# Block 0's third layer by seven products, v later in the rounds, first weights requested by progress, and another order of the last products

## The diff under test

Block 0's third layer takes the path of the other blocks: `plain2` goes, and `product2` reads its weights from areas in which VectorE and ScalarE form them (`w2_raw`, `w2_t1`, `w2_x`, `w2_t3`, `w2_cast`), the first of them during the last products of layer two. The rounds no longer all hold one v unit: rounds 0 and 1 have none, rounds 6 and 7 two, and the weights of the projections are requested in a matching order. Layer one's raw weights from group 3 on are requested only when TensorE has done a given number of units. Block 1's first projection weights go into their staging tiles after a product of block 0's third layer instead of after the sixth or the eighth plain output. In the last block product 2 moves from the second place to the last, and the outputs leave in another order.

```diff
-F2_ORDER = [1, 2, 5, 6, 7, 4, 3]
+F2_ORDERS = [[1, 2, 5, 6, 7, 4, 3]] * (NB - 1) + [[1, 5, 6, 7, 4, 3, 2]]
+OUTPUTS = [["c11", "c22", "c21", "c12"]] * (NB - 1) + [["c22", "c21", "c12", "c11"]]
...
-ROUND = "f q f k f v".split()
+ROUNDS = ["f q f k f".split()] * 2 + ["f q f k f v".split()] * 4 + ["f q f v k f v".split(), "f q v f k f v".split()]
...
-WP_ORDER = [("qk", 0), ("v", 0), ("v", 1), ("qk", 1), ("qk", 2), ("qk", 3), ("qk", 4), ("v", 2), ("v", 3),
-            ("qk", 5), ("qk", 6), ("qk", 7)]
-WP_CASTS = {-1: 3, 0: 4, 1: 5, 2: 6, 3: 7, 4: 10, 5: 11, 6: 12, 7: 12}
+WP_ORDER = [("qk", 0), ("qk", 1), ("v", 0), ("v", 1), ("qk", 2), ("qk", 3), ("qk", 4), ("qk", 5), ("qk", 6),
+            ("v", 2), ("v", 3), ("qk", 7)]
+WP_CASTS = {-1: 2, 0: 3, 1: 5, 2: 6, 3: 7, 4: 8, 5: 9, 6: 12, 7: 12}
...
             for g in range(8):
+                if g >= 3:
+
+                    e.wait_ge(p_f0, [5, 9, 12, 15, 19][g - 3])
                 load(("a", g), dk0a.ap()[g])
                 load(("b", g), dk0b.ap()[g])
...
                 elif b:
-                    e.wait_ge(p_pl, 8 if n % 2 else 6)
+                    m = [1, 5, 2, 4][n]
+                    e.wait_ge(p_w, f2_done(0, 1, m))
+                    e.wait_ge(v_h2, 4 if n >= 2 else 3)
...
             for n in range(8):
-                if n == 6:
+                if n == 1:
+                    for i in range(2):
+                        store_w2(2, i)
+                        store_w2(1, i)
+                if n == 2:
+                    for i in range(2):
+                        store_w2(3, i)
                     load_stage(1, 0)
                     load_stage(1, 2)
+                    load_stage(1, 1)
...
+                    if b == 0:
+                        if kc % 8 == 0 and c == 0:
+                            if m == 1:
+                                e.wait_ge(v_b2, 1)
+                            else:
+                                e.wait_ge({2: v_b2, 5: v_t1w, 6: a_t2w, 7: v_t3w, 4: a_t4w, 3: v_r22w}[m],
+                                          i + (2 if m == 2 else 1))
+                        if m in (7, 4, 3):
+                            w = ring_tile(("k2", {7: 1, 4: 2, 3: 3}[m], i))[:].bitcast(F8)
                         else:
-                            ring_wait(e, key)
-                    w = ring_tile(key)[:].bitcast(F8)
+                            w = quad(h1, {1: "s2", 2: "a21", 5: "s3", 6: "s4"}[m])[:, i * 2048:(i + 1) * 2048].bitcast(F8)
...
-                if b == 0:
-                    for n in range(8):
-                        for k in OP_BEFORE0.get(n, []):
-                            outproj(0, k)
-                        plain2(n)
-                    outproj(0, 7)
-                else:
-                    for k in range(14):
-                        for n in OP_BEFORE.get(k, []):
-                            outproj(b, n)
-                        product2(b, k % 2, F2_ORDER[k // 2])
+                for k in range(14):
+                    for n in OP_BEFORE[b].get(k, []):
+                        outproj(b, n)
+                    product2(b, k % 2, F2_ORDERS[b][k // 2])
...
-                if b == 1 and k == 0:
-                    e.wait_ge(s_w2, 16 * 6)
...
+            def w2_cast(which, i):
+                if which == 2:
+                    w, s, bias, scale = quad(h1, "s4")[:, i * 2048:(i + 1) * 2048].bitcast(U8), a_t2w, 3.0, -2.0
+                else:
+                    w, s, bias, scale = ring_tile(("k2", 2, i))[:], a_t4w, -4.0, 2.0
+                e.wait_ge(v_x4w, i + 1)
+                e.activation(w.bitcast(F8), w, AF.Copy, bias=bias, scale=scale, saturate=False).then_inc(s, 1)
...
+                    if b == 0 and 1 <= k < 5:
+                        w2_cast(2 if k < 3 else 4, (k - 1) % 2)
...
+            def w2_raw(qi, i, area, m):
+
                 e.wait_ge(p_w, f1_done(0, 7, m))
...
+            def w2_t1(i):
+
+                r11, r12 = ring_tile(("k2", 0, i))[:], ring_tile(("k2", 1, i))[:]
+                ring_wait(e, ("k2", 1, i))
+                e.wait_ge(v_b2, 1)
+                or2(r12)
+                mark(e.tensor_tensor(r11.bitcast(U16), r12.bitcast(U16), r11.bitcast(U16), op=ALU.subtract))
+                settle()
+                e.wait_ge(p_w, f1_done(0, 7, 7))
+                e.tensor_scalar(quad(h1, "s3")[:, i * 2048:(i + 1) * 2048].bitcast(U32), r11.bitcast(U32), 6, None,
+                                op0=ALU.logical_shift_left).then_inc(v_t1w, 1)
...
-                    for g in {0: (0, 1), 2: (2,), 3: (3,), 4: (4,), 6: (5,), 7: (6,)}.get(r, ()):
-                        h1_sums(b, g)
+                    if r != 5:
+                        h1_sums(b, [0, 1, 2, 3, 4, 0, 5, 6][r])
...
-                    if b and 51 <= t < 54:
+                    if 51 <= t < 54:
                         h2_sums(t - 51, b)
-                    if b == 0 and t in (51, 53):
-                        w2_conv((t - 51) // 2)
+                    if b == 0 and t == 52:
+                        w2_raw(0, 0, "s2", 6)
+                        w2_raw(0, 1, "s2", 6).then_inc(v_b2, 1)
+                    if b == 0 and t == 54:
+                        w2_raw(2, 0, "a21", 5).then_inc(v_b2, 1)
+                        w2_t1(0)
+                    if b == 0 and t == 55:
+                        w2_t1(1)
                 combine(b, wg(b, 7), 3, 0, f1_done(b, 7, 3))
                 if b == 0:
-                    w2_conv(2)
-                    w2_conv(3)
-                    for n in range(8):
-                        if n < 2:
-                            w2_sums(n)
-                        finish(0, n)
...
+                    w2_raw(2, 1, "a21", 5).then_inc(v_b2, 1)
                     h2_sums(3, b)
...
+                    w2_x(0)
+                    w2_x(1)
+                    w2_t3(0)
+                    w2_t3(1)
```

More of the change, by code:

```diff
@@ L139, in build_nc @@
     s_w2 = sem("dma_w2_store")
-    s_w2a = sem("dma_w2_T1_store")
+    s_w2a = sem("dma_w2_T3_store")
+    s_w2b = sem("dma_w2_T4_store")
     s_Q = [sem(f"dma_Q{i}") for i in range(4)]
@@ L171, in build_nc @@
     a_t4 = sem("act_T4")
-    a_w2 = sem("act_w2")
+    a_t2w = sem("act_w2_T2")
+    a_t4w = sem("act_w2_T4")
     d_s2 = sem("dve_s2")
@@ L193, in build_nc @@
     v_c22 = sem("dve_block0_B22")
-    v_w2 = sem("dve_w2_sums")
-    v_w2c = sem("dve_w2_signs")
+    v_b2 = sem("dve_w2_raw")
+    v_t1w = sem("dve_w2_T1")
+    v_x4w = sem("dve_w2_X4")
+    v_t3w = sem("dve_w2_T3")
+    v_r22w = sem("dve_w2_B22")
     v_rope = sem("dve_rope")
@@ L209, in wg @@
     def wg(b, g):
-        return g if b == 0 else 8 + 10 * (b - 1) + g
+        return 10 * b + g
     def wg2(b, c):
-        return 8 + 10 * (b - 1) + 8 + c
+        return 10 * b + 8 + c
     def f1_done(b, g, m):
@@ L218, in f2_done @@
     def f2_done(b, c, m):
-        return 7 * wg2(b, 0) + 2 * F2_ORDER.index(m) + c + 1
+        return 7 * wg2(b, 0) + 2 * F2_ORDERS[b].index(m) + c + 1
     ring = {}
@@ L244, in build_nc @@
                 ring_seq.append(("f1", b, g, m))
-        for m in F2_ORDER:
+        for m in F2_ORDERS[b]:
             for i in range(2):
@@ L304, in phase_a @@
     def phase_a():
-        f = 0
+        f = v = 0
         for r in range(-1, 8):
-            for kind in ROUND if r >= 0 else ["f"] * FIRST_F:
-                yield kind, r, f if kind == "f" else r
+            for kind in ROUNDS[r] if r >= 0 else ["f"] * FIRST_F:
+                yield kind, r, f if kind == "f" else v if kind == "v" else r
                 f += kind == "f"
+                v += kind == "v"
     def x3_tile(g):
@@ L353, in ring_key_free @@
             qi, i = key[1:]
-            return [(s_w2a, 16 * 2)] if qi == 1 else [(v_w2, 2)]
+            if qi == 0:
+                return [(v_x4w, i + 1)]
+            if qi == 1:
+                return [(p_w, f2_done(0, 1, 7)), (s_w2a, 16 * 2)]
+            if qi == 2:
+                return [(p_w, f2_done(0, 1, 4)), (s_w2b, 16 * 2)]
+            return [(p_w, f2_done(0, 1, 3))]
         if kind == "d":
@@ L464, in _ @@
                             load_seq(base + 8 + [0, 2, 3, 4, 0, 5, 6, 7][r])
-                        if r == 3:
-                            if b >= 2:
-                                load_q(b, "v", 2)
+                        if b >= 2 and r < 6 or 4 <= r < 6:
+                            load_q(b, "qk", r + 2)
+                        if r == 5:
+                            load_q(b, "v", 2)
                             load_q(b, "v", 3)
-                        if b >= 2 and r < 6 or 3 <= r < 6:
-                            load_q(b, "qk", r + 2)
                     for j in range(4):
@@ L497, in _ @@
                 if b == 0:
-                    for n in range(4):
-                        load_seq(n)
-                    for n in range(4, 8):
+                    for n in range(8):
                         load_seq(n)
@@ L587, in store_w2 @@
                 if w == 0:
```

(181 more changed lines are left out.)

54 lines of the change are left out of this document (15 added, 39 removed).

## What the kernel has to compute

```python
xn = layernorm(x)                                  # x: 8 x 2048 x 1024, float32
# attention: q, k, v projections of xn, rope on q and k, 16 heads of 64,
# causal window of 250 positions, softmax, output projection
s = attn(xn, in_proj_w, out_proj_w)
# feed-forward, weights of booleans read as +1 and -1
h = relu(s0 * concat([xn, -xn]) @ sign(k0)) * 2    # 2048 -> 4096
h = relu(s1 * h @ sign(k1)) * 2                    # 4096 -> 4096
g = silu(s2 * h @ sign(k2))                        # 4096 -> 1024
return x + s * g
```

## The kernel as it stood

| | |
|---|---|
| median of 3 runs (lowest to highest) | 1536.97 us (1530.83 to 1550.17) |
| profiled execution, time and span | 1535.36 us, 1533.8 us |
| TensorE busy | 1494.6 us (97%) |
| VectorE, ScalarE busy | 816.6 us (53%), 539.1 us (35%) |
| chain that ended last | PE 91%, DMA 6%, DVE 1%, issue 1%, ACT 1% |
| 0 to 45 us: TensorE busy, share of DMA | 26.50 us, 0.95 |
| 45 to 90 us: TensorE busy, share of DMA | 39.36 us, 0.98 |
| 335 to 410 us: TensorE busy | 75.00 us |
| 410 to 465 us: TensorE busy | 52.13 us |

### Its profile

How to read it: one execution, slowest core, us unless ns; L and a number is a source line. 1 busy time by engine, 2 the same in 40 slices (tenths; PEclk the granted TensorE clock), 3 DMA queues, 4 the chain that set the end, 5 groups by cost and what they waited for, 6 DMA issues and landing times.

```text
span 1533.8 us, 30985 instructions; the slowest of 8 cores (1522.6 to 1533.8 us)
## 1 busy us (share of the span) xinstructions
PE 1494.6 (97%) x11152; PEld 1017.8 (66%) x11152; DVE 816.6 (53%) x1908; ACT 539.1 (35%) x1002; POOL 89.5 (6%) x164
## 2 busy tenths in 40 slices
PE   5899999999999999999999999999999999999998
PEld 2346888884444688888444488888644458888853
DVE  4688677645145645555246664455434664545434
ACT  4445656534143333431122243333102233334211
POOL 2110010011210000000010000000000000000000
PEclk9999999999999999999999999999999999999999
DMA  9985977896883587867472286788555337766742
GB/s 287 311 272 162 220 196 213 203 221 182 272 296 125 162 198 197 189 172 202 147 232 84 96 236 175 191 195 181 167 195 162 122 126 173 175 171 175 191 139 80
DMA packets 182773, 287.47 MB, mean 187 GB/s; under 512 B 121312, under 2 KB 121440, under 8 KB 180064
## 3 DMA queue, kind: packets, MB, share of 16 engines
q1 hardware_dynamic: 163712, 207.88, 50.6%
q0 software_dynamic: 18912, 77.61, 16.3%
HBM read 217.29 MB, written 41.94 MB: 169 GB/s over the span
## 4 chain that ended last, share of the span: by engine, by line
PE 91%; DMA 6%; DVE 1%; issue 1%; ACT 1%; DVEq 0%; SPq 0%; POOL 0%; ACTq 0%; POOLq 0%
PE ps L840 49%; PE ps L725 12%; PE ps L884 9%; PE ps L747 7%; PE ps L925 4%; PE ps L909 4%; PE ps L760 3%; DMA ringF<-k 2%; PE ps L776 2%; PE ps L796 1%; DMA w0s<-ringF 1%; DMA ringF<-k0b 1%; DMA stage<-wp 1%; DMA xb<-x 0%; DVE ringF L1182 0%
## 5 line engine op out<-in xcount | busy, mean ns | idle before, releaser
L840 PE MATMUL ps<-h,ringF 128*128 128x256 f16 x6368 | 707.1, 273 | 0.2
L840 PEld LDWEIGHTS ps<-h,ringF 128*128 128x128 fp8e4 x6368 | 617.3, 98 | 84.2 <-issue 10.5
L725 PE MATMUL ps<-xn,ringF 128*128 128x512 f16 x1024 | 240.1, 383 | 7.7 <-DVE ringF L1178 4.8
L1016 ACT ACTIVATE P<-T,mng 128x384 f16<-128x384 f32 (+2 forms) x256 | 149.3, 584 | 145.1 <-DVE mng L1349 145.0
L725 PEld LDWEIGHTS ps<-xn,ringF 128*128 128x128 fp8e4 x1024 | 100.7, 98 | 131.1 <-issue 12.6
L1002 ACT ACTIVATE h<-ps,small 128x512 f16<-128x512 f32 x128 | 87.9, 688 | 223.9 <-PE ps L725 223.9
L884 PE MATMUL ps<-ringF,h 128*128 128x512 fp8e4 x672 | 149.4, 379 | 0.0
L1349 DVE CUSTOM_DVE_ANT_0 T<-ps,mask 128x384 f32<-128x384 f32 (+2 forms) x256 | 124.3, 528 | 40.1 <-PE ps L776 39.6
L747 PE MATMUL ps<-xn,ringP 128*128 128x512 f16 x512 | 121.8, 381 | 5.6 <-DVE qT L1275 2.9
L884 PEld LDWEIGHTS ps<-ringF,h 128*128 128x128 f16 x672 | 65.7, 98 | 78.7
L747 PEld LDWEIGHTS ps<-xn,ringP 128*128 128x128 bf16 x512 | 50.2, 98 | 67.7 <-issue 8.7
(11 more groups left out here) (107 smaller groups left out, 1195.6 us busy)
## 6 DMA issues: line engine op xcount, KB each, us to landing
ringF<-k SPq DMA_DIRECT2D x130, 512.0 KB, 4.5
ringF<-w1s SPq DMA_DIRECT2D x96, 512.0 KB, 4.0
stage<-wp POOLq DMA_DIRECT2D x20, 1024.0 KB, 15.4
ringP<-wps SPq DMA_DIRECT2D x40, 512.0 KB, 5.6
ringF<-w0s SPq DMA_DIRECT2D x24, 512.0 KB, 7.2
ringF<-w2s SPq DMA_DIRECT2D x24, 512.0 KB, 4.1
wps<-ringP POOLq DMA_DIRECT2D x16, 512.0 KB, 8.9
w1s<-ringF POOLq DMA_DIRECT2D x16, 512.0 KB, 4.8
```

Source lines behind the costliest of these rows:

```text
L725: ins = e.matmul(ps[bk][:], w[:, col:col + 128], xn[:, kc * 512:kc * 512 + 512], start=kc == 0, stop=kc == 7)
L840: ins = e.matmul(ps[bk][:, fc * 256:fc * 256 + 256], w[:, col:col + 128], a[:, kc * 256:kc * 256 + 256], start=fresh and fc == 0 and kc == ...
L1016: e.activation(dst, src, AF.Exp, bias=mng[:, col:col + 1], scale=-1.0, accum_out=sums[:, col:col + 1]).then_inc(a_exp, 1)
```

## On the chip

New time over old: 0.9957, so close to no change.

The changed kernel takes 1531.01 us against 1537.4 us (medians of 20 runs each). The ratio is 0.9957 with a 95% interval of 0.9939 to 0.9974, that is 6.6 us faster (0.0043 x 1537.4) where 14.2 us had been summed up. The ratio leaves out executions in which one die of the chip ran at a lower clock and longer, so it is not the quotient of the two medians.

The account below looks back on a forecast made before the run. The prediction took TensorE as the bound in block 0's third layer. Gains of 6.9 (products), 4 (first stage), 2.5 (block 1 start) and 0.8 us (end) summed to 14.2 us, giving 1523 us, between 1513 and 1534.

Parts of the forecast that it names:

- Seven products instead of eight: Block 0's third layer: 224 matmuls suffice, 32 fall away, 6.9 us gained if the combined weights are ready in time.
- The first stage: Block 0's first stage: late v and held-back first-layer loads free transfers for q/k weights; 4 of 10.4 us counted.
- 10.4 us of waits: TensorE's listed waits in block 0's first stage, on first-layer weights, rope and a q/k cast; 4 us counted as gain.
- 4.8 us on first-layer weights: TensorE's wait on first-layer weights in block 0's first stage, one part of the 10.4 us.
- on rope: TensorE's wait of 2.9 us on rope in block 0's first stage, one part of the 10.4 us.
- wait of 2.7 us on a cast of q/k weights: TensorE's wait on a cast of q/k weights in block 0's first stage, one part of the 10.4 us.
- The other half of the step: Block 0's first stage: holding back first-layer loads frees transfers for q/k weights; shares the 4 us with moving v.
- The start of block 1: TensorE's 2.9 us wait on ScalarE's eviction there shrinks because the next weights are requested earlier; 2.5 us counted.
- The last block: At the end the last product feeds the silu straight from PSUM, without VectorE's 0.69 us combination; 0.8 us with handover.
- The rival that was named for a slower kernel: Lumped weight sums hold product 6 some 12 us, tighter first rounds cost 8 us more: 1550 us; no separate chance given.
- its other half: Rival's part on block 0's first stage: the tighter first rounds cost 8 us more in rope.

## Review

### Why the prediction was half right

**Seven products instead of eight: right.** 6.9 us were expected from 32 matmuls fewer at 0.215 us, and block 0's third layer went from 69.1 to 62.4 us, 6.7 us. The weight sums were ready in time: the products wait for nothing in the trace. This is the cause of the measured gain. With the products and the earlier staging for block 1 that comes with them, and nothing else of the change, the kernel was 7.4 us faster (ratio 0.9952, 0.9931 to 0.9974); the whole change came to 6.6 us, so no gain from its other parts is to be seen. The staging was not run by itself.

**The first stage: wrong in sign, and the main reason for the missing time.** The step was that moving v out of the first rounds and holding back first-layer loads would free transfers for the q and k weights, and that 4 us of the 10.4 us of waits would go. This is the step of the prediction that failed: the waits stayed (11.0 us on the core that is now slowest), and the stage ended 1.8 us later (127.9 to 129.8 us, medians of the cores). The size of 1.8 us is rough, since three kernels with the same first stage ended it at 127.9, 127.2 and 126.6 us; the sign is not, since the three kernels with v late ended it at 129.8 to 133.5 us. The waits were read as work that stood in the way; they were the place where v had been almost free. And 3.2 of the 4.8 us on first-layer weights lie at 21 us, ahead of the first round, where a move of v cannot reach; every core had them before and after. Up to about 78 us transfers set the pace. Windows of the changed kernel on its slowest core (us, busy us of PE, PEld, DVE, ACT and POOL, granted clock, DMA share, GB/s):

```profile
40.00:60.00 20.00, 17.92 (x76) 7.59 (x75) 12.20 (x21) 8.81 (x8) 2.38 (x4) 0.91 0.98 311
60.00:78.00 18.00, 14.15 (x58) 5.81 (x57) 13.54 (x27) 6.40 (x8) 1.60 (x3) 0.91 0.98 315
78.00:133.00 55.00, 53.85 (x251) 24.05 (x249) 43.73 (x82) 23.35 (x27) 5.31 (x10) 1.00 0.62 209
```

DMA is busy for 0.98 of the time up to 78 us while TensorE stands for 5.9 us of 38; from then on TensorE is the bound (53.85 of 55 us) and the transfers are not. VectorE passes the pace on, as its timeline on that core shows:

```profile
70.12 0.69 DVE L1184 TENSOR_SCALAR ringF<-ringF 128x1024 uint32<-128x1024 uint32 x1 [3.35 <-DMA ringF<-k0b]
...
74.80 0.72 DVE L1272 STREAM_SHUFFLE swp<-ps 128x512 f32<-128x512 f32 x1
...
76.80 0.69 DVE L1277 TENSOR_TENSOR qT<-rtr,swp 128x512 bf16<-128x512 f32 x1
```

It waits 3.35 us for raw first-layer weights, converts them, forms sums of the first layer, and only then takes up the rope of round 2, whose end at 77.5 us lets TensorE start round 3's q at 77.74 us. A wait named "on rope" is thus a wait on a transfer, one step back. In the kernel before, a core reached the same q at 77.8 us with three v units done; this one had done one. The lines of that core, VectorE first, then TensorE:

```profile
70.14 0.69 DVE L1182 TENSOR_SCALAR ringF<-ringF 128x1024 uint32<-128x1024 uint32 x1 [3.21 <-DMA ringF<-k0b]
...
76.80 0.69 DVE L1275 TENSOR_TENSOR qT<-rtr,swp 128x512 bf16<-128x512 f32 x1
```

```profile
77.83 1.89 PE L747 MATMUL ps<-xn,ringP 128*128 128x512 f16 x8 [2.75 <-ACT ringP L993]
```

This is the wait of 2.7 us on a cast of q/k weights that the prediction counted. The rope that the same q needs ended at 77.49 us, behind the transfer shown, so without the cast the q could have started only some 0.2 us sooner. The two units left over came later, when TensorE has no spare time, at 1.73 us each, and the casts of v's second half of weights, put off as well, added a wait of 1.06 us before the first of the doubled v units.

The runs separate the parts. With v put back into every round and all else as changed, the stage ended at 126.0 us instead of 129.8 us. Moving v alone in the kernel before made the stage 5.5 us longer and the kernel 0.37% slower (1.0016 to 1.0058). Not all of this is standing time: where the first-layer weights were requested at once, units behind the longer waits also ran slowed, for 2.8 us of the way from 30 us to round 3's q with v late and for none with v in every round (medians of the cores), at granted clocks of 0.91 and 1.00 on the core that was looked at. With the requests by progress there was no such difference (1.5 us with v late, 1.7 us with v in every round), and there standing time alone grew, from 3.7 to 6.9 us between 30 us and that q. The other half of the step may have been right: taking out only the requests by progress made the stage end at 131.8 us, 2.0 us later, or 1.1 us later than in a second profile of the whole change, which is within the spread named above. The Trainium skill bears on why such requests can matter: "DMA: Bandwidth & Descriptors", under "Issuing engines are not separate DMA queues", says that transfers started by different engines end up on the same 16 DMA engines and interleave. The trace is in line with it, in that first-layer weights requested by one engine and projection weights requested by another together fill a DMA share of 0.98; no run here takes the two apart.

**The start of block 1: right on the slowest cores, too large for the chip.** 2.5 us were expected from a wait of 2.9 us that ScalarE's late eviction caused. It was read on the slowest core alone. There block 1 up to its third layer took 313.0 us before, and 308.5 us after on the core that is now slowest: 4.5 us, more than the wait, because two units behind it had run slowed as well (TensorE, kernel before):

```profile
431.14 2.75 PE L725 MATMUL ps<-xn,ringF 128*128 128x512 f16 x8 [2.87 <-ACT h L1002]
433.69 2.75 PE L747 MATMUL ps<-xn,ringP 128*128 128x512 f16 x8
```

But the median core went from 308.7 to 308.3 us, since half of the cores had stood at 308.3 us already. The time is that of the slowest core, so part of the term counts, but once a slow core gains, the next one sets the end.

**The last block: half of it seen.** 0.8 us behind the last matmul were expected and came (5.7 to 4.9 us). Not expected was that the new order makes product 7 the first to give an output, and the silu of that output needs a table load on ScalarE. Timeline of all engines in the last block of the changed kernel:

```profile
1486.83 0.69 DVE L1336 TENSOR_TENSOR s<-s,ps 128x512 f32<-128x512 f32 x1
1487.65 1.28 ACT L1065 ACT_TABLE_LOAD   x1 [21.78 <-DVE s L1336]
1488.94 0.72 ACT L1065 ACTIVATE g<-s,small 128x512 f32<-128x512 f32 x1
1489.84 0.69 DVE L1374 TENSOR_TENSOR g<-g,ps 128x512 f32<-128x512 f32 x1 [2.32 <-ACT g L1065]
...
1490.67 1.89 PE L936 MATMUL ps<-ringP,qT 128*128 128x512 bf16 x8 [1.36 <-DVE g L1374]
```

The third output projection needs the PSUM bank that this output frees, two steps behind the load, and stands 1.36 us, much as long as the load of 1.28 us. With the former order, in the kernel with the products alone, the load lay at 1462.17 us, early in the layer, ahead of an output whose bank was not wanted soon, and waits of this kind came to 0.4 us in all on six of the eight cores. The Trainium skill, "ScalarE: Activation LUTs", under "What ACT_TABLE_LOAD costs", gives 1283 ns for the load, which agrees. The same section of the Trainium skill adds about 1380 ns of drain for every switch; none is seen here, where the activation starts 1.29 us after the load's start, after ScalarE had been idle for 21.78 us. Some 0.6 us more, on four of the eight cores, are waits of late v units on stored projection weights in later blocks; with v in every round they were gone and the stretch took 805.5 us. So the stretch from block 1's third layer to the last matmul grew by 1.6 us in all.

**The sum.** By medians of the cores: -6.7 (products) + 1.8 (first stage) - 0.4 (block 1) + 1.6 - 0.8 (last stretch and tail) - 0.5 (layer two, not explained) = -5.0 us, beside the 6.6 us measured on the slowest core. Of the 9.2 us between this and the forecast of 14.2 us, the first stage makes up 5.8 us, block 1 2.1 us and the last stretch 1.6 us. The rival that was named for a slower kernel, weight sums arriving in one lump and holding up product 6, did not occur; its other half, tighter first rounds, came true in its direction, with 1.8 us in place of 8 us, and with transfers as the cause and not VectorE's own work.

What stays open is the size on the clock: sessions differ (0.9957 and 0.9982 for the same kernel), and single cores stand up to 11 us longer in layer two of block 0 in some executions, which the time of the slowest core takes over. The medians of the stage times hang less on that, but each comes from one execution. Why units behind a wait ran slowed in some kernels and cores and not in others stays open too.

### What to carry to other kernels

Before moving independent matmuls away from waits, ask what ends the waits: where transfers pace a stretch, such work is almost free there (two v units, 3.5 us of work, changed the arrival at the next q by 0.8 us in one pair of kernels and by -0.3 us in another) and costs its full length wherever TensorE is the bound, so it belongs into the stretch with the waits. Follow a wait one step back before it is priced; "on VectorE" was a DMA here. Where the slowest core is the metric, read a wait on several cores before counting it.

### What the runs showed of the hardware that was not expected

A longer wait can cost twice. With v moved alone in the kernel before, TensorE stood 4.10 us, and behind it two units of eight matmuls took 3.57 and 3.04 us instead of 1.89 us, at a mean granted clock of 0.59 over 76 to 84 us, that is partly at the lower of its two levels (1.2 instead of 2.4 GHz). Seven of eight cores showed this delay, one of eight in the kernel before. At the start of block 1 of the kernel before, two units took 2.75 us each behind a wait of 2.87 us. With first-layer weights requested at once, units slowed in this way cost 2.8 us up to the q of round 3 with v late and none with v in every round, so there the v units had also kept the clock up; with requests by progress they cost 1.5 and 1.7 us, so it is no rule.

Under full load a transfer takes several times as long to land: first-layer weights of 512 KB took a median of 11.8 to 15.4 us in the changed kernel, with the DMA share near 0.98, where other weight tiles of the same size, loaded mostly in later, less loaded stretches, took 3.7 to 5.5 us. A request put off is then not as much later in landing: the group 3 weights were asked for at 32.0 us instead of 9.1 us, and VectorE started on them at 43.4 us instead of 41.6 us (medians of the cores of the changed kernel and of the one before).
